# Second attention on 32-row strips of TensorE, maxima by pairs of heads, and another order of the front

### What does this kernel compute?

```python
x = x + attn0(_ln(x))   # rotary, 16 query heads of 64, 4 key/value heads, LoRA of rank 8 on Wq, Wk, Wv, Wo
x = x + ffn0(_ln(x))    # 8 experts of 512 (gelu), top 2, weights shaped by a language softmax
x = x + attn1(_ln(x))   # 16 heads of 8, below
x = x + ffn1(_ln(x))    # 32 experts of 64 (silu, gated), top 4 of 4 groups of 8, and a shared expert

def attn1(x):           # E = 128, d = 8
    q, k, v = split(x @ W_qkv + b_qkv)                    # each (B, 256, 16, 8)
    energy = einsum('bqhe,bkhe->bqhk', q, k)
    attn = softmax(energy, axis=-1) / sqrt(E)
    return einsum('bihv,bvhd->bihd', attn, v) @ W_out + b_out
```

### What does the change do?

- `exp1` reads the 32-row keys directly, for every head; the padded copies, their DMAs and zero fills are gone, and the load of `spread` moves up.
- `max1` treats two heads at once, on neighbouring 32-row strips and into two banks, with their matmuls alternating. The banks are the same two; the pair waits for both maxima of the pair before.
- The front: the LoRA pieces have a semaphore each and a new load order; the Wo folds are split in four, share bank 6, come after the first five `roped`, and the first output waits for them; eight matmuls of zeros stand in three places instead of four in one.
- The reciprocal square root's first guess takes one VectorE instruction fewer.
- All four orders are new.

```diff
-WARM = 4
+WARM, WARM_FOLD, WARM_TURN = 3, 3, 2
 TENSOR_ORDER = (
-    "foldw*2 foldo foldw*2 xT0 foldo roped*5 values scores roped scores roped xT0 scores roped turnp*2 scores "
+    "foldw*2 xT0 foldw*2 roped*5 foldo values roped foldo scores foldo scores roped foldo xT0 scores turnp roped "
...
-    "out1 max1*2 token1 again1 max1*2 exp1*2 attn1 max1 exp1 max1 exp1 project1 again1 max1*2 out1 exp1 max1*2 "
-    "exp1*2 max1 again1 exp1 max1 exp1 max1 out1 exp1*2 turn4 again1 exp1*2 logits1 exp1 out1 exp1*2 up1*2 out1 "
+    "fill1*2 exp1 max1 out1 exp1 max1 again1 out1 exp1 max1 token1 exp1 max1 again1 attn1 exp1*2 max1 project1 "
+    "exp1*2 max1 exp1 again1 exp1 out1 max1 exp1*2 out1 exp1*2 turn4 again1 exp1*2 logits1 exp1*2 out1*2 up1 "
...
+                def zeros_by(n):
+                    for _ in range(n):
+                        pe.matmul(bank[7][:, 0:S], cw1[:, 0, :], cw1[:, :, :].rearrange("p t c -> p (t c)"), start=True,
+                                  stop=True)
...
-                    pe.wait_ge(lora_loaded, 16 * len(WPIECES))
+                    pe.wait_ge(lora_loaded[n], 16)
...
+                def fold(n):
+                    half = n // 2
+                    if n == 0:
+                        pe.wait_ge(lora_o_loaded, 32)
+                        pe.wait_ge(spun_ready, 2)
+                    if n == 2:
+                        pe.wait_ge(fold_copied, 1)
+                    for j in range(2 * n, 2 * n + 2):
+                        mm = pe.matmul(bank[6][:, j % 4 * D:(j % 4 + 1) * D], lora_oa[:, j * P:(j + 1) * P], lora_ob,
+                                       start=True, stop=True)
+                    if n % 2:
+                        mm.then_inc(fold_psum, 1)
...
-                def scores1(u):
-                    s, h, g, j = h1_of(u)
-                    rows = slice(PAD1 * j, PAD1 * (j + 1))
...
-                    if u >= 2:
-                        pe.wait_ge(max1_ready, u - 1)
-                    for t in range(T):
-                        mm = pe.matmul(bank[2 + u % 2][:, t * S:(t + 1) * S], turn1[s][0][rows, g, t * P:(t + 1) * P],
-                                       turn1[s][1][rows, g, :], start=True, stop=True)
-                    mm.then_inc(scores1_psum, 1)
+                def scores1(n):
+                    s, h, g, j = h1_of(2 * n)
+                    pe.wait_ge(turned1_out, 4 * s + (2 if n and g < 2 else 4))
+                    if n:
+                        pe.wait_ge(max1_ready, 2 * n)
+                    for t in range(T):
+                        for b in range(2):
+                            rows = slice(PAD1 * (j + b), PAD1 * (j + b + 1))
+                            mm = pe.matmul(bank[2 + b][:, t * S:(t + 1) * S], turn1[s][0][rows, g, t * P:(t + 1) * P],
+                                           turn1[s][1][rows, g, :], start=True, stop=True)
+                            if t == T - 1:
+                                mm.then_inc(scores1_psum, 1)
...
                 def scoresT(u):
                     s, h, g, j = h1_of(u)
-                    rows, k = slice(PAD1 * j, PAD1 * (j + 1)), turn1[s][1]
-                    if j < NALONE[s]:
-                        rows, k = slice(0, P), k_alone[s][:, j]
-                        pe.wait_ge(alone_ready[s][g // 2], 16 * NALONE[s])
+                    rows = slice(PAD1 * j, PAD1 * (j + 1))
...
-                        mm = pe.matmul(bank[u % 2][:, t * S:(t + 1) * S], k[rows, g, t * P:(t + 1) * P],
+                        mm = pe.matmul(bank[u % 2][:, t * S:(t + 1) * S], turn1[s][1][rows, g, t * P:(t + 1) * P],
                                        turn1[s][0][rows, g, :], start=True, stop=True)
...
-                    step(dve.tensor_scalar(r.bitcast(I32), v.bitcast(I32), 1, None, ALU.logical_shift_right))
-                    yield from after()
-                    step(dve.tensor_scalar(r.bitcast(I32), r.bitcast(I32), -1.0, float(0x5F3759DF), ALU.mult, ALU.add))
+                    step(dve.tensor_scalar(r.bitcast(I32), v.bitcast(I32), -0.5, float(0x5F3759DF), ALU.mult, ALU.add))
```

More of the change, by code:

```diff
@@ L79 @@
 TENSOR_ORDER = (
-    "foldw*2 foldo foldw*2 xT0 foldo roped*5 values scores roped scores roped xT0 scores roped turnp*2 scores "
-    "turnp*2 roped outs roped scores outs roped turnp*2 roped turnp*2 outs values scores*2 turnp*2 outs roped "
-    "scores roped outs turnp*2 roped scores roped outs turnp*2 roped scores*2 turnp*2 roped outs turnp*2 roped "
-    "outs roped scores outs turnp*2 project0 turnp scores*2 turnp project0 turnp*2 outs scores outs turnp*2 outs "
[11 rows of a table removed]
-SCALAR_ORDER = (
[L97 to L100, removed]
[3 rows of a table removed]
@@ L105 @@
-VECTOR_ORDER = (
[L106 to L109, removed]
[12 rows of a table removed]
+    "foldw*2 xT0 foldw*2 roped*5 foldo values roped foldo scores foldo scores roped foldo xT0 scores turnp roped "
@@ new lines @@
+    "scores turnp roped turnp outs turnp roped scores outs roped turnp*2 roped turnp scores*2 outs values turnp*2 "
+    "roped turnp outs scores*2 roped turnp*2 roped outs roped turnp*2 roped outs scores*2 outs turnp*2 roped "
+    "turnp*2 outs scores roped turnp*2 roped outs scores*2 turnp*2 project0 turnp*2 outs scores project0 turnp "
[11 rows of a table added]
+SCALAR_ORDER = (
+    "highw*2 ropek highw*2 high*3 foldo values exps*2 scale exps*2 scale*2 exps foldo scale exps*2 pair scale "
+    "exps scale*2 pair exps*2 scale*3 exps values pair exps*3 scale*2 pair scale*2 exps pair exps*3 scale pair "
+    "scale*3 pair exps*3 scale*2 pair exps*3 scale pair scale*2 exps scale*2 exps*3 pair scale*3 exps pair exps "
[4 rows of a table added]
@@ new lines @@
+VECTOR_ORDER = (
+    "side0*11 sumw*2 side0*2 sumw*2 spin side1 spin*3 sum spin sum side1*3 low*2 side1 sum spin side1 max low "
+    "side1*4 max side1 inv spin max*2 side1*2 inv*2 probT inv max spin max probT spin max*2 inv probT*2 spin "
+    "inv*2 max*2 spin probT inv probT*2 inv spin inv max*4 probT*3 spin inv*4 max*2 spin probT spin max probT "
+    "spin max inv*2 spin probT*2 inv*2 max*3 probT*2 spin inv max probT inv*2 probT max spin inv max probT*2 "
+    "inv*2 spin max probT*2 inv max*3 inv*2 probT inv probT max*2 side0*3 probT inv probT side0 max*2 side0 inv "
[10 rows of a table added]
@@ L123 @@
 POOL_ORDER = (
-    "loww*3 load0 loww sum high low sum*2 high*2 low sum*2 high low*2 foldo*2 high sum*2 low sum high*2 low*2 "
-    "low1*5 sum*2 high low high*2 low*2 sum high low1*3 sum low high sum low1*2 high sum high low*2 sum*2 low1*2 "
-    "high*2 sum low*2 low1*5 high low*2")
+    "loww*4 sum load0 sum*2 high*3 low sum low*2 foldo high sum low high sum high low*2 sum foldo sum*2 high*3 "
+    "low1*2 low*3 low1*3 sum*2 high sum high*2 low low1 low sum low1 sum low high low1*2 high low*2 low1 sum "
@@ L129, in pieces_of @@
+    "low1*2 high low sum high sum low low1*2 high low1*3 low")
 def pieces_of(order):
@@ L248, in transformer_layers @@
                   for n in range(2)] for area in (kT_area[:, :], w1_0h[:, :])]
-        NALONE = (HPG - 1, HPG)
-        k_alone = [area[:, 0:NALONE[s] * G1 * S].rearrange("p (j g s) -> p j g s", j=NALONE[s], g=G1)
-                   for s, area in enumerate((wqkv0, w1_0l))]
         v1 = [aT_area[:, n * T * NH1 * PAD1:(n + 1) * T * NH1 * PAD1].rearrange("p (t h c) -> p t h c", t=T, h=NH1)
@@ L278, in transformer_layers @@
         x_loaded = [signal(f"x_loaded{s}") for s in range(NS)]
-        lora_loaded, ident_loaded, lora_o_loaded = signal("lora_loaded"), signal("ident_loaded"), signal("lora_o_loaded")
+        lora_loaded = [signal(f"lora_loaded{n}") for n in range(len(WPIECES))]
+        ident_loaded, lora_o_loaded = signal("ident_loaded"), signal("lora_o_loaded")
         wq_loaded = [signal(f"wq_loaded{n}") for n in range(len(WPIECES))]
@@ L312, in transformer_layers @@
             "qkv1_psum", "qkv1_ready", "stacked1", "turned1", "turned1_out"))
-        alone_zeroed = [signal(f"alone_zeroed{s}") for s in range(NS)]
-        alone_ready = [[signal(f"alone_ready{s}{n}") for n in range(G1 // 2)] for s in range(NS)]
         scores1_psum, max1_ready, again_psum, again_ready, scoresT_psum, exp1_ready, group_psum, o1_ready = map(
@@ L439, in _ @@
                     sp.dma_start(wq_raw[:, c], a["wqkv0"][:, c]).then_inc(wq_loaded[n], 16)
-                    if n == 0:
+                    if n == 2:
                         sp.dma_start(x_in[:, 1], a["x"][:, 1]).then_inc(x_loaded[1], 16)
@@ L461, in _ @@
                 for s in range(NS):
[L462 to L469, removed]
-                for s in range(NS):
                     sp.wait_ge(y_ready, s + 1)
@@ L522, in roped @@
                         pe.wait_ge(spun_ready, r)
-                    if r in (1, 2):
-                        pe.wait_ge(fold_copied, 3 - r)
                     if r == XT_AT:
@@ L589, in outputs0 @@
                     if p == 0:
-                        pe.wait_ge(spun_ready, 2)
```

(52 more changed lines are left out.)

### What did one profiled run look like?

One profiled execution on the slowest core, in us unless ns is written; L12 is line 12 of the kernel. 1 busy time (PEld: TensorE's weight loads), 2 busy tenths in 40 slices (PEclk: granted clock), 3 DMA queues, 4 the chain that ended last, 5 costly groups with the idle time before them and its releaser, 6 DMA issues.

```text
span 247.3 us, 5601 instructions; the slowest of 8 cores (244.7 to 247.3 us)
## 1 busy us (share of the span) xinstructions
PE 233.3 (94%) x1902; PEld 199.8 (81%) x1902; DVE 185.1 (75%) x624; ACT 150.0 (61%) x394; POOL 58.3 (24%) x104
## 2 busy tenths in 40 slices
PE   6697799999999999999999999998999989999995
PEld 4577687777778678999999988966666788999995
DVE  3457978879878972867469867575698899899672
ACT  2233878898989999453465643676557933733140
POOL 1215859969897020020000000000000000000000
PEclk9999979999999999999999999999999999999999
DMA  5998800022013997050000200440340000000000
GB/s 121 324 269 281 290 4 3 1 85 56 33 36 89 337 298 258 0 183 1 0 3 1 64 3 0 175 167 0 78 150 34 3 0 0 4 0 3 0 21 24
DMA packets 5929, 21.01 MB, mean 85 GB/s; under 512 B 1493, under 2 KB 2854, under 8 KB 5006
## 3 DMA queue, kind: packets, MB, share of 16 engines
q1 hardware_dynamic: 4654, 10.95, 15.4%
q0 software_dynamic: 864, 9.24, 11.0%
q10 hardware_dynamic: 384, 0.46, 0.8%
HBM read 19.47 MB, written 0.26 MB: 80 GB/s over the span
## 4 chain that ended last, share of the span: by engine, by line
PE 78%; DVE 10%; ACT 6%; DMA 2%; issue 2%; ACTq 1%
PE bank L652 11%; PE bank L483 9%; PE bank L478 9%; PE bank L479 7%; PE bank L480 7%; PE bank L856 6%; PE bank L596 6%; PE bank L564 4%; PE bank L744 4%; PE bank L713 3%; PE bank L758 3%; PE bank L608 3%; DMA aT_area<-in_lora_ob 2%; ACT probs L1002 2%; PE bank L839 2%
## 5 line engine op out<-in xcount | busy, mean ns | idle before, releaser
L1032 ACT ACTIVATE h_area<-bank,b 128x256 f32<-128x256 f32 x64 | 25.5, 477 | 25.5 <-PE bank L480 16.1
L1067 ACT ACTIVATE k_area<-bank,b 128x256 f32<-128x256 f32 x34 | 15.9, 475 | 26.2 <-PE bank L480 26.1
L652 PE MATMUL bank<-w,h_area 128*128 128x128 f32 x256 | 30.9, 276 | 0.0
L995 ACT ACTIVATE probs<-bank,nmax 128x256 f32<-128x256 f32 x64 | 29.9, 488 | 1.3 <-DVE nmax L1326 1.1
L652 PEld LDWEIGHTS bank<-w,h_area 128*128 128x128 f32 x256 | 29.7, 192 | 0.3
L1002 ACT ACTIVATE probs<-probs,rsums 128x256 f32<-128x256 f32 x64 | 28.0, 527 | 1.9 <-DVE rsums L1334 1.9
L478 PE MATMUL bank<-xT_l,w_h 128*128 128x256 f32 x88 | 26.0, 295 | 0.6 <-DVE stage L1625 0.6
L480 PE MATMUL bank<-xT_h,w_h 128*128 128x256 f32 x88 | 25.3, 288 | 0.0
L1302 DVE COPY probs<-bank 128x512 f32<-128x512 f32 x32 | 21.2, 685 | 3.5 <-PE bank L483 3.4
L1326 DVE TENSOR_REDUCE nmax<-bank 128x2 f32<-128x512 f32 x32 | 20.6, 681 | 0.7 <-PE bank L564 0.6
L1046 ACT ACTIVATE probs<-bank 128x512 f32<-128x512 f32 x32 | 18.1, 597 | 4.7 <-PE bank L744 4.3
(11 more groups left out here) (215 smaller groups left out, 559.8 us busy)
## 6 DMA issues: line engine op xcount, KB each, us to landing
stage<-in_w SPq DMA_DIRECT2D x4, 544.0 KB, 5.5
w_h<-in_w POOLq DMA_DIRECT2D x1, 2176.0 KB, 15.8
stage<-in_w SPq DMA_DIRECT2D x4, 512.0 KB, 5.1
w<-in_w SPq DMA_DIRECT2D x1, 2048.0 KB, 14.5
w_0h<-in_w POOLq DMA_DIRECT2D x1, 2048.0 KB, 9.8
w_0l<-in_zeros POOLq DMA_DIRECT2D x1, 2048.0 KB, 9.0
wqkv<-in_zeros POOLq DMA_DIRECT2D x1, 1536.0 KB, 12.8
w<-in_w SPq DMA_DIRECT2D x1, 1088.0 KB, 11.3
```

Of the source, the lines that this page charges most:

```text
L652: mm = pe.matmul(bank[4 + ee % 2][:, t * D:(t + 1) * D], hT[:, (ee % 2) * 4 + c, t * P:(t + 1) * P], w2_0[:, 4 * (ee % E0) + c, :], start= ...
L995: act.activation(prob[:, i % 4, t, :], s_bank(i)[:, t * S:(t + 1) * S], ACT.Exp, bias=nmax[:, i % 4, t:t + 1], accum_out=psums[:, i % 4, t ...
L1032: act.activation(hT[:, c % 8, :], bank[n % 2][:, c % 2 * S:(c % 2 + 1) * S], ACT.Gelu, bias=b1_0[:, c % C0:c % C0 + 1]).then_inc(hid0_read ...
```

### What were the times without the change?

| | |
|---|---|
| median of 3 runs | 249.83 us (249.33 to 250.28) |
| profiled execution | 249.06 us, span of its slowest core 247.3 us |
| spans of the 8 cores | 244.7 to 247.3 us |
| busy: TensorE, VectorE, ScalarE, GpSimd | 233.3, 185.1, 150.0, 58.3 us |
| chain that ended last | PE 78%, DVE 10%, ACT 6%, DMA 2%, issue 2% |

### What was expected?

TensorE's own list was taken to set the pace, with VectorE and ScalarE close behind. From 249.8 us, 4.5 us (second attention) and 1.5 us (front) came off: 243.8 us, 8 in 10 between 239.5 and 249.5.

### Did it help?

New time over old: 1.0303, so slower.

The changed kernel takes 257.29 us (median of 4 runs, 256.52 to 258.14) against 249.68 us of the kernel before in the same comparison: a ratio of 1.0303, 95% interval 1.0256 to 1.035. It is slower by 7.6 us. The profiled execution took 257.95 us, and the span of its slowest core, core 1, is 256.2 us.

The account below looks back on a forecast made before the run.

Parts of the forecast that it names:

- 4.5 us gained in the second attention: Second attention: about half of 9 us saved on TensorE reaches the end, since VectorE has only 2.7 us to spare.
- 1.5 us in the front: Front: first roped product 2.8 us earlier, less some 1.3 us for half folds moved into the first attention; net 1.5 us.
- the clock's term: Second attention: 32-row work might halve the clock for some 10 us, costing 10 us, near 254 us; slower overall: 0.13.
- 5.8 us by pairs of maxima: Second attention: 32 heads of maxima become 16 pairs at 0.5 instead of 0.86 us each, 5.8 us of TensorE.
- 3.2 us by exponents without switches: Second attention: without switches between 32 and 128 rows, 32 exponents' heads take 0.33 instead of 0.43 us, saving 3.2 us.
- first rotated product: Front: the first roped product, at 16.36 us behind two Wo folds and their load, starts near 13.5 us, 2.8 us earlier.
- the folds' term: First attention: four half Wo folds moved out of the front come back there, costing some 1.3 us.

### Why was the prediction wrong?

**What was forecast.** 243.8 us: 4.5 us gained in the second attention, 1.5 us in the front, with a fall of the clock named as the way in which it could end on the other side. The kernel took 257.3 us.

**The main cause: TensorE's clock in the second attention.** With the exponents' scores on 32 rows instead of 128, the granted clock of 180 to 200 us, 1.00 on all cores before, came to 0.66 to 0.83. Two runs isolate it. The kernel before with nothing changed but the rows of these matmuls took 253.15 us instead of 249.65, and the changed kernel with nothing put back but the padded keys took 253.6 instead of 257.3. So 3.5 to 3.7 us, about half of the 7.6, belong to this one part, and they were lost partly behind it: the start of the next layer ran with matmuls 0.21 us apart instead of 0.12 until the clock rose. The step of the prediction that failed is the clock's term in its sum, which it put at nothing. It named the right mechanism, a clock halved by work on a quarter of the rows, but as an outcome with a small chance, and gave no row for holding it unlikely: the rows with 1.00 are from a kernel that ran most exponents on 128 rows. Its price for that case, 10 us for 10 us of work at half speed and an end near 254 us, was too high for this part alone (3.5 to 3.7 us), and the kernel still ended at 257.3 us, because the gains that the price was set against did not come either.

**A second, earlier fall.** From the second attention on, the falls in the profiled executions of the eight kernels stand in two separate stretches. The table counts the cores, out of eight, whose granted clock is below 1.00 in each stretch.

| kernel | 156 to 180 us | 180 to 212 us |
|---|---|---|
| before | 0 | 0 |
| before with the new front | 0 | 0 |
| before with 32-row exponents | 0 | 5 |
| changed, padded keys back | 1 | 0 |
| changed, padded keys and front both back | 4 | 0 |
| changed | 6 | 8 |
| changed, exponents' matmuls doubled | 8 | 8 |
| changed, the two heads of a pair one after the other | 8 | 8 |

The later fall goes with the rows of the exponents. The earlier one comes only in kernels that have the pairs of maxima and the new orders of the second attention, even with padded keys, and costs 1.2 to 2.5 us of the second attention there (55.1 to 56.4 us instead of 53.9). Whether the pairs or the orders bring it was not isolated; the alternation inside a pair is not needed for it. The prediction had no term for it.

**What the gain was worth.** The prediction took 9 us off TensorE, 5.8 us by pairs of maxima and 3.2 us by exponents without switches, and let half reach the end. On a core of the changed kernel whose clock held until 188 us (core 4), a pair does take 0.43 us, as one head alone did before:

```profile
169.62 0.50 PE L706 MATMUL bank<-w_0h 32*128 32x256 f32 x4
170.05 1.07 PE L749 MATMUL bank<-probs,aT_area 128*32 128x256 f32 x16
```

But two heads that stood next to each other took hardly more in the kernel before (its core 3, 0.44 us for both):

```profile
182.38 0.51 PE L713 MATMUL bank<-w_0h 32*128 32x256 f32 x4
182.82 1.07 PE L758 MATMUL bank<-probs,aT_area 128*32 128x256 f32 x16
```

There 22 of the 32 heads already stood so (counted on core 4, 0.43 to 0.83 us for two), and the prediction's 0.86 us for two heads held only for the other ten. Five pairs in place of ten heads alone make some 2.2 us (an estimate, 10 times 0.43 less 5 times 0.43), not 5.8. The Trainium skill, "TensorE: Matmul & The Clock Gate", section "Why this matters for your kernels", says that one matmul of 32 rows takes as long as one of 128, and that the gain is that several strips run at once. The two heads in the time of one agree with it, but they did not need the new form: with the two heads of a pair one after the other instead of alternating, a pair took 0.44 us as well. The other 3.2 us rested on the reading that half of a head's 0.43 us is lost at a switch between 32 and 128 rows. With all of them on 32 rows a single head of exponents ahead of a pair of maxima still took 0.49 to 0.52 us in three places of core 4, so the loss is there without a switch of rows. In two other places, where the trace has exponents and maxima overlapping, six such matmuls took 0.52 and 0.57 us; what decides between the two is open. TensorE's busy time from first exponents to last fell by 2.8 us, 33.54 to 30.70, but the stretch only by 0.4 us:

```profile
153.60:188.10 34.50, 30.70 (x268) 20.19 (x268) 25.98 (x82) 22.42 (x47) 0.00 (x0) 1.00 0.01 1
```

against, for the same core of the kernel before,

```profile
157.50:192.40 34.90, 33.54 (x284) 23.64 (x283) 26.77 (x87) 24.36 (x50) 0.53 (x1) 1.00 0.24 77
```

The rest became idle time. ScalarE now waited 8.3 us for exponents' scores in this stretch (4.3 before), while TensorE waited 1.7 us ahead of pairs (L706), which need both maxima banks free and their turned inputs, and 1.2 us ahead of exponents (L735):

```profile
PE bank L706 <- DVE rope_area L1579: 1.2, 2, 0.8
PE bank L735 <- ACT probs L1045: 0.7, 2, 0.4
PE bank L706 <- ACT w_0h L1021: 0.5, 1, 0.5
PE bank L735 <- ACT w_0h L1038: 0.5, 1, 0.5
```

With the clock at 1.00 throughout (the changed kernel with padded keys), the second attention took 53.9 us instead of 54.5 and the part behind it 54.6 instead of 53.6, where two groups of outputs instead of one now stand after the last exponents: 0.4 us more in all (-0.6 + 1.0). The 32-row form of the exponents, in the kernel before and on the three cores that kept the clock, gained 0.3 to 0.4 us (107.7 or 107.8 us instead of 108.1). So by these two runs next to nothing of the forecast 4.5 us was left even at the full clock.

**The front.** Forecast: first rotated product at 13.5 instead of 16.4 us, four half folds of 1.3 us in all inside the first attention, a net of 1.5 us. Put into the kernel before by itself, the new front made it 2.0 us slower (251.35 us instead of 249.37). The first product starts at 11.07 us on a core whose clock rises early (core 4 of after; its last eight folds ahead of the product take 1.67 us) and at 14.96 us on one where it does not (core 3; 3.09 us), and five of the eight cores of after were of the second kind, with first scores at 24.0 to 25.1 us; the profiled slowest core of the kernel before, with the first product at 16.36 us, was too. On those the folds that stood ahead of it return before and right after the first scores, which start at 25.0 instead of 24.5 us. A half fold takes 0.64 us at the full clock (core 3 of after):

```profile
24.33 0.71 PE L506 MATMUL bank<-aT_area 8*128 8x128 f32 x4
24.97 0.97 PE L558 MATMUL bank<-kT_area,w_l 64*128 64x256 f32 x12
```

The four of them are some 2.5 us and not 1.3. From the first scores to the first maxima 114.4 to 114.6 us pass on the cores with the clock at 1.00 from 24 to 40 us, 1 us more than the 113.4 us of such cores of the kernel before. On two cores of after a fall of the clock adds to that (0.72 on core 0, whose first scores start at 20.0 us, and 0.68 on core 1, in 24 to 40 us). On core 1 it lies at 28 to 38 us, among folds and scores of 8 and 64 rows (stretches of 2 us):

```profile
26.00:28.00 2.00, 1.30 (x12) 1.07 (x12) 1.98 (x6) 2.00 (x7) 1.64 (x4) 0.93 1.06 279
28.00:30.00 2.00, 2.00 (x15) 1.78 (x12) 1.92 (x6) 0.04 (x2) 1.00 (x2) 0.50 0.90 348
30.00:32.00 2.00, 2.00 (x9) 1.42 (x7) 1.99 (x6) 1.93 (x7) 0.69 (x2) 0.50 0.53 176
```

It reached the first maxima at 142.1 us, 2.7 us behind a neighbour (core 3) with the same first scores, and it is the core that sets the kernel's time. The core that ended last in the kernel with padded keys had the same fall (clock 0.68 in 24 to 40 us, first maxima at 142.1 us). The steps that failed are the folds' term, priced at half, and one timeline worked out for eight cores that each have their own clock, where the slowest counts.

**The sum.** Exponents on 32 rows 3.5 to 3.7 us, the front 2.0 us, the pairs and later orders at full clock some 0.4 us: about 6 of 7.6 us. The rest was not isolated. The earlier fall of the clock took 1.2 us on the slowest core of the kernel with padded keys (164 to 172 us, 0.79) and is of its size, but why some cores have it and others not stays open. So does how much of the front's 2.0 us is the folds' new place and how much the clock: only the front as a whole was moved.

### What carries over to other kernels?

Padding the contraction to all 128 rows cost 0.3 to 0.4 us here and kept TensorE's clock from 180 to 212 us on every core: before taking padding away, look for the granted clock of every core, not the slowest's, and count the work behind the change as exposed to it. Freeing TensorE where VectorE and ScalarE are within a few microseconds of it mostly made idle time (2.8 us less work, 0.4 us less time). And in a kernel whose time is that of the slowest of eight cores, a front that is faster on some cores and later on one is a loss; read the spread of the cores first.

### What did the runs show that was not expected?

- The clock can fall with TensorE busy 9.86 of 10 us just before (the kernel before with 32-row exponents, core 2), and hold at 1.00 with it busy 17.29 of 20 us when the exponents ran on 128 rows. In stretches of 2 us it is 1.00 or 0.50, other values standing only where it changes; the Trainium skill, "TensorE: Matmul & The Clock Gate", "Part 1: The HAM clock gate (the "warmup" mystery)", says likewise that the clock gate, in the kernels measured there, was only ever at its half or its full rate.
- In the first 20 us the rows give a granted clock of 1.00 on core 3 of after while its matmuls of 256 columns stand 0.21 us apart (15.34, 15.55, 15.77 us), the distance of half the clock; on core 4 they stand 0.12 us apart at 11.3 to 11.5 us. A later fall on core 4 (0.21 us apart from 12.0 to 15.0 us) is in the rows, with 0.50 in 12 to 14 us. In the front the distances must be read beside the clock's column.
- The same program in the same execution had cores that kept the clock through the 32-row exponents and cores that lost it: 246.1 us at 1.000 and 251.1 us at 0.945 in the kernel before with 32-row exponents.
